# Who issues the first row loads, and where the next block is turned in the last stage

## The chip, the cores and the metric

The kernel runs on one core of a Trainium2 chip, written in Bass: the program of each engine is laid down by hand, and semaphores order them. The metric is the device time of one execution in microseconds, the median of several runs. One execution was also recorded with the hardware profiler, and every row below is from it.

## The reference

One layer of a language model with 32 sequences of 96 tokens, width 128, all in float32: token embedding with an additive attention, then an attention of 8 heads, then a mixture of experts with a feed-forward on top. The change touches the last part alone:

```python
h = _ln(x, ln1_g, ln1_b)                          # 3072 rows of 128
logits = (h @ Wr) @ codebook.T / TEMP             # 64 experts
vals, idx = top_k(softmax(logits), 2); w = vals / sum(vals)
eo_e = silu(h @ W1[e] + b1[e]) @ W2[e] + b2[e]     # 128 -> 512 -> 128, for the two chosen experts of a row
shared = (silu(h @ Ws1 + bs1) @ Ws2 + bs2) * 0.25
hmoe = sum_k w_k * eo_k + shared
f = silu(_ln(hmoe, ffln_g, ffln_b) @ Wf1 + bf1) @ Wf2 + bf2
out = x + hmoe + f
```

## The kernel before, in words

**The attention stages** (`in_turns`, up to about 665 us) go over 48 pairs of sequences. They leave the normalised rows transposed in SBUF (`hall`), and POOL scatters the rows by expert into a table in DRAM (`rows_dram`, semaphore `scat`). DVE then works out which page of that table and which expert each tile of 128 rows belongs to (`ttab`).

**The shared expert** has 12 blocks of 256 rows. Block j is `shared1(j)` on PE, `silu_shared(j)` on ACT (L643 to L654), `shared2(j)` on PE, `shared_rows(j)` on DVE. Blocks 0 to 7 run while the routing ends; blocks 8 to 11 come after the experts (`SHARED_LATE`).

**The experts' tiles**: 84 in this run, one after another, software pipelined by hand. For tile t: its rows are loaded to `hrow` (a ring of 8 in the memory of `prT`; `load_rows`, L700, issued by ACT), its expert's weights, 578 KB, to one of 16 slots of `arena` (`load_expert`, L414, issued by SyncE, SP for short). PE turns the rows (`tile_turn`), DVE scales them (`hb_affine`, tile `hbT`), PE does `expert1`, ACT the SiLU, PE `expert2`, DVE adds the bias (`eo_copy`, tile `gT`), POOL scatters the result to DRAM (`eo_dram`). The first 8 row loads stand on ACT between `silu_shared(4)` and `silu_shared(5)`; later ones follow the SiLU of each tile (`next_rows`). SP issues 16 weight loads at once; each further one waits for a tile's `eo`. After the 24th, SP issues one load of all of x back from DRAM, 3072 rows of 512 bytes (`res<-x_dram`, L431, by the helper of L354). DVE adds the last bias to it at tiles 13 to 16 (`add_fbf2`, L1201 to L1207).

**The last stage** goes over the 12 blocks again. On DVE, `mixture(j)` (L1240 to L1264) weighs the two experts' rows, takes mean and variance, has POOL do the root, and writes `fn` (in the memory of `gT`, L1263); `output(j)` (L1267 to L1273) adds the second product and the residue. DVE's order is written out:

```python
for j in range(NB):
    mixture(j)
    if j:
        output(j - 1)
```

On PE, `f_turn(j)` (L1659 to L1663) transposes `fn` of block j, `last1(j)` is the product with `Wf1`, `last2(j)` (L1675 to L1682) the one with `Wf2`. On ACT, `f_affine(j)` scales the transposed block to `fT` (memory of `prT`, L760) and `silu_last(j)` (L755) fills `fh`. `output(j)` waits for `f2`, the end of `last2(j)`; `f_turn(j)` waits for `fn`, the end of `mixture(j)`; `last1(j)` waits for `fT`.

Of the kernel before, what the change touches and what calls it, by code (L numbers as in the profile page):

```python
# [13 lines left out]
B, N, D = 32, 96, 128  # L14
# [6 lines left out]
E, DR, TOPK, DSH = 64, 64, 2, 256  # L21
SC2 = DSH // D
TILE = 128
SLOTS = 16
ROWS_AHEAD = 8
# [4 lines left out]
MAXT = FIXED + MOST * BLOCK  # L30
# [4 lines left out]
NB = NT // G  # L35
NBT = G * TILE
RELAY = BLOCK + 1
PAGES = E * T // TILE
# [3 lines left out]
DC = D + 1  # L42
NO_ID = 8192
SHARED_LATE = 4
QG = 4
SPLIT = 2
QM = N // (QG * SPLIT)
CQ = 3
CPB = QM // CQ
CH = G * CPB  # L50
CW = SPLIT * QG * CQ * N
TRING = 4
# [13 lines left out]
def known(value):  # L66

    return isinstance(value, int)
# [36 lines left out]
def program(nc, io, out):  # L105
    with ExitStack() as ctx:
        def sb(name, shape, dt=F32):
            return ctx.enter_context(nc.sbuf_tensor(name, shape, dt))
# [5 lines left out]
        rows_dram = nc.dram_tensor("rows_dram", ((PAGES + 1) * TILE, DC), F32).ap()  # L114
# [90 lines left out]
        hrow = [prT_all[:, r * DC:(r + 1) * DC] for r in range(ROWS_AHEAD)]  # L205
# [33 lines left out]
        ttab = sb("ttab", [1, 2 * MAXT + 2], I32)  # L239
# [50 lines left out]
        s_h, s_st = ([s[f"{n}{r}"] for r in range(ROWS_AHEAD)] for n in ("h", "st"))  # L290
# [6 lines left out]
        def gate(eng, sem, value):  # L297

            eng.wait_ge(sem, value)
            eng.sem_inc(s["gate"], 1)  # L300
# [6 lines left out]
        def number(t):  # L307

            return t if known(t) else t[0] * BLOCK + (FIXED + t[1])

        def of_ring(t, size):

            return (t if known(t) else FIXED + t[1]) % size
# [8 lines left out]
        def later(t, n):  # L322
            return t + n if t + n < FIXED else (0, t + n - FIXED)
# [10 lines left out]
        def tile_less(t, n):  # L334
# [4 lines left out]
                return (t[0], t[1] - n)  # L339
            return (t[0] - 1, t[1] - n + BLOCK) if not known(t[0]) or t[0] > 0 else FIXED + t[1] - n  # L340

        def of_pair(t, p):

            return t[:, bass.ds(p * G * TOPK, G * TOPK)]
# [7 lines left out]
        def _(sp):  # L352
# [61 lines left out]
            def load_expert(t):  # L414
                slot = of_ring(t, SLOTS)
                e = sp.value_load(ttab[0:1, bass.ds(number(t), 1)], min_val=0, max_val=E - 1)
                sp.dma_start(wslot[:, slot, :], io["wpack"][bass.ds(e, 1), :, :]).then_inc(s_w[slot], 16)
# [5 lines left out]
                    gate(sp, s["eo"], number(t) + 1)  # L423
                load_expert(later(t, SLOTS) if known(t) else (t[0] + 1, t[1]))

            for t in range(SLOTS):
                load_expert(t)
            for t in range(FIXED):
                if t == BLOCK:
# [147 lines left out]
        def _(act):  # L577
# [66 lines left out]
            def silu_shared(j):  # L644
                if j == 0:
                    act.wait_ge(s["filled"], 16 + 32 * FILLS)
                    act.preload_act_table(ACT.Silu)
                act.wait_ge(s["sh_ps"], j + 1)
                if j >= 2:
                    act.wait_ge(s["ys"], j - 1)  # L650
                for c in range(SC2):
                    last = act.activation(sh[:, j % 2, c, :], big[j % 2][:, c * NBT:(c + 1) * NBT], ACT.Silu,
                                          bias=bs1[:, c:c + 1])
                last.then_inc(s["sh"], 1)  # L654
# [42 lines left out]
            in_turns(act, body)  # L697


            def load_rows(t):  # L700
                r = of_ring(t, ROWS_AHEAD)
                page = act.value_load(ttab[0:1, bass.ds(number(t) + (MAXT + 2), 1)], min_val=0, max_val=PAGES)
                act.dma_start(hrow[r], rows_dram.rearrange("(t p) c -> t p c", p=TILE)[bass.ds(page, 1), :, :]
                             .rearrange("a p c -> (a p) c")).then_inc(s_h[r], 16)

            def next_rows(t):
                if known(t):
                    act.wait_ge(s["toff"], t + 1)
                else:
                    gate(act, s["toff"], number(t) + 1)  # L710
                load_rows(later(t, ROWS_AHEAD) if known(t) else (t[0] + 1, t[1]))

            for j in range(2, 5):
                silu_shared(j)
            act.wait_ge(s["scat"], 16 * TOPK * B)
            act.wait_ge(s["ttab"], 1)
            for t in range(ROWS_AHEAD):
                load_rows(t)
            for j in range(5, NB - SHARED_LATE):
                silu_shared(j)  # L720

            def silu(t):
                act.wait_ge(s["g1"], number(t) + 1)
                i, slot = of_ring(t, 2), of_ring(t, SLOTS)
                for c in range(FC):
                    last = act.activation(act_h[:, i, c * TILE:(c + 1) * TILE],  # L726
                                          big[i][:, c * TILE:(c + 1) * TILE], ACT.Silu,
                                          bias=wslot[:, slot, 2 * DFF + c:2 * DFF + c + 1])
                last.then_inc(s["silu"], 1)

            for t in range(FIXED):
                silu(t)
                next_rows(t)
# [6 lines left out]
            for r in range(BLOCK):  # L740
                silu((last, r))
            for j in range(NB - SHARED_LATE, NB):
                silu_shared(j)
# [31 lines left out]
        def _(dve):  # L775
# [64 lines left out]
            def add(p, c):  # L840
# [5 lines left out]
                    ring[c % TRING].rearrange("p (x m n) -> p x m n", m=CQ, n=N),  # L846
                    qv.unsqueeze(3).to_broadcast([D, SPLIT * QG, CQ, N]),
                    kv.unsqueeze(1).unsqueeze(1).to_broadcast([D, SPLIT * QG, CQ, N]), ALU.add)\
                    .then_inc(s["add"], 1)
# [215 lines left out]
            def shared_rows(j):  # L1065
                dve.wait_ge(s["ys"], j + 1)
                dve.scalar_tensor_tensor(ysh[:, j, :].rearrange("p (g d) -> p g d", g=G),
                                         [b_s, b_qk][j % 2][:, 0:NBT].rearrange("p (g d) -> p g d", g=G), SHARED,
                                         bs2q[:, :].unsqueeze(1).to_broadcast([128, G, D]), ALU.mult, ALU.add)\
                    .then_inc(s["ysh"], 1)  # L1070
# [105 lines left out]

            for j in range(2, NB - SHARED_LATE):
                shared_rows(j)
# [50 lines left out]

            for j in range(NB - SHARED_LATE, NB):  # L1230
                shared_rows(j)
# [52 lines left out]
        def _(pe):  # L1284
            pe.wait_ge(s["ld_a"], 16 * 5)

            def score(p, c):
# [5 lines left out]
                g, cc = c // CPB, c % CPB  # L1293
                t = ring[c % TRING].rearrange("p (s a m n) -> p s a m n", s=SPLIT, a=QG, m=CQ)
                for m in range(CQ):
                    line = QM * g + CQ * cc + m
                    for a in range(QG):
                        last = pe.matmul(b_s[32 * a:32 * a + 32, 0:SPLIT * N], apad[:, 31 - line:63 - line],  # L1298
# [198 lines left out]
            def shared1(j):  # L1497
                if j >= 2:
                    pe.wait_ge(s["sh"], j - 1)
                for c in range(SC2):  # L1500
                    last = pe.matmul(big[j % 2][:, c * NBT:(c + 1) * NBT], ws1[:, c * D:(c + 1) * D],  # L1501
                                     hall_t[:, j * NBT:(j + 1) * NBT], start=True, stop=True)
                last.then_inc(s["sh_ps"], 1)
# [82 lines left out]
            last.then_inc(s["trow"], 1)  # L1586
            for j in range(5, NB - SHARED_LATE):
                shared1(j)
                shared2(j - 1)
            shared2(NB - SHARED_LATE - 1)  # L1590

# [67 lines left out]
            def f_turn(j):  # L1659
                pe.wait_ge(s["fn"], j + 1)  # L1660
                for g in range(G):
                    last = pe.transpose(b_o[:, g * TILE:(g + 1) * TILE], fn[:, g, :], ident[:, :])
                last.then_inc(s["fT_ps"], 1)  # L1663

            def last1(j):
                pe.wait_ge(s["fT"], j + 1)
                if not (known(j) and j == 0):
                    pe.wait_ge(s["fa"], FC * j)
                for c in range(FC):
                    last = pe.matmul(big[c // 2][:, (c % 2) * NBT:(c % 2 + 1) * NBT], wf1[:, c * D:(c + 1) * D],  # L1670
                                     fT[:, :], start=True, stop=True)
                    if c % 2:
                        last.then_inc(s["f1"], 1)

            def last2(j):  # L1675
                if not (known(j) and j == 0):
                    pe.wait_ge(s["of"], j)
                for c in range(FC):
                    pe.wait_ge(s["fa"], FC * j + c + 1)
                    for g in range(G):  # L1680
                        last = pe.matmul([b_s, b_qk][g][:, 0:D], fh[:, c, g * TILE:(g + 1) * TILE], wf2[:, c, :],  # L1681
                                         start=(c == 0), stop=(c == FC - 1))  # L1682
                last.then_inc(s["f2"], 1)
# [10 lines left out]

            def step(j):
                last1(j - 1)
                last2(j - 1)
                f_turn(j)

            step(1)  # L1700
            with pe.Fori(2, NB) as j:
# [55 lines left out]
```

## Time and profile before

| | |
|---|---|
| median of 3 runs | 931.44 us (930.72 to 931.5) |
| the profiled execution | 933.18 us |
| its span, first to last instruction | 931.3 us |
| mean granted TensorE clock | 0.938 |
| PE busy | 794.0 us (85%) |
| DVE busy | 678.1 us (73%) |
| ACT busy | 641.2 us (69%) |
| POOL busy | 306.6 us (33%) |
| HBM read and written | 65.93 and 113.34 MB, 192 GB/s over the span |

Busy shares are averages over stages with different limits, so they don't say what one edit is worth. PE is busiest, but its stages near 668 us and after 877 us each have their own waits. The profile's chain of waits gives PE 29% of the span, DMA 2%, and ACT's queue 1%. In every view, times are counted from the span's start, and a name such as `big<-hbT,arena` reads as the tile written and the tiles read, without buffer numbers.

### The profile page before, as it was taken

How to read it: one execution, taken by the hardware profiler on the slowest of the kernel's cores; microseconds unless marked ns; L12 is line 12 of the kernel's file. 1: busy time of each engine (PE TensorE's matmuls, PEld its weight loads, DVE VectorE, ACT ScalarE, POOL GpSimd, SP SyncE). 2: the span in 40 equal slices, each digit the busy share in tenths (PEclk: the TensorE clock that was granted, in tenths of full speed). 3: DMA queues.
4: the chain of work that ended last, by engine and by line, in shares of the span. 5: the costliest groups of instructions: out<-in, count | busy, mean ns of one | idle time of the engine just before them, and what ended most of it. 6: DMA issues, size and time to landing. Idle time of an engine off the chain costs nothing. (4 is left out here: it accounts for less than half of the span.)

```text
span 931.3 us, 22653 instructions
## 1 busy us (share of the span) xinstructions
PE 794.0 (85%) x7286; PEld 611.9 (66%) x7286; DVE 678.1 (73%) x2213; ACT 641.2 (69%) x1450; POOL 306.6 (33%) x382
## 2 busy tenths in 40 slices
PE   2166899989989889889889899997686999999687
PEld 1144566766656567557656666675486999999576
DVE  4287898999999998999999999564323434443675
ACT  3356798888888987888888888664143556665444
POOL 6700021232342333223223323444223455554111
PEclk9677899999999989999999999997889999999899
DMA  8407898889889889879779789880399998694400
GB/s 193 61 4 160 187 204 190 181 197 207 190 192 207 189 191 206 192 171 207 164 176 207 168 179 205 187 187 16 114 403 368 315 372 316 224 359 146 140 29 28
DMA packets 82300, 177.70 MB, mean 191 GB/s; under 512 B 8244, under 2 KB 35339, under 8 KB 82240
## 3 DMA queue, kind: packets, MB, share of 16 engines
q1 hardware_dynamic: 64384, 163.48, 70.0%
q0 software_dynamic: 5760, 7.92, 3.3%
q10 hardware_dynamic: 12096, 5.55, 2.2%
q8 instruction: 32, 0.52, 0.2%
q14 instruction: 28, 0.23, 0.1%
HBM read 65.93 MB, written 113.34 MB: 192 GB/s over the span
## 5 line engine op out<-in xcount | busy, mean ns | idle before, releaser
L845 DVE TENSOR_TENSOR arena<-qT,b_qk 128x2304 f32<-128x2304 f32 x128 | 323.4, 2540 | 1.7 <-DVE v_bias L871 0.3
L583 ACT ACTIVATE arena<-arena 128x2304 f32<-128x2304 f32 x128 | 271.4, 2120 | 40.5 <-DVE arena L845 39.6
L1298 PE MATMUL b_s<-arena,apad 128*32 128x192 f32 x3072 | 164.4, 352 | 30.5 <-ACT p L592 24.1
L1298 PEld LDWEIGHTS b_s<-arena,apad 128*32 128x32 f32 x3072 | 92.0, 115 | 90.0 <-issue 26.9
L726 ACT ACTIVATE act_h<-big,arena 128x128 f32<-128x128 f32 x336 | 96.1, 369 | 77.3 <-PE big L1615 77.3
L511 POOL TENSOR_TENSOR kept<-kept,rs 96x384 f32<-96x384 f32 x64 | 52.7, 824 | 227.6 <-DVE rs L995 227.6
L557 POOL DMA_INDIRECT eo_dram<-gT,toff x84 | 82.4, 981 | 109.9 <-DVE gT L1193 106.3
L626 ACT ACTIVATE kept<-kept,mx 96x96 f32<-96x96 f32 x256 | 92.5, 366 | 25.9 <-DVE mx L988 25.9
L1615 PE MATMUL big<-hbT,arena 128*128 128x128 f32 x672 | 90.3, 278 | 8.5 <-DVE hbT L1182 8.5
L1615 PEld LDWEIGHTS big<-hbT,arena 128*128 128x128 f32 x672 | 82.9, 194 | 9.1 <-DVE hbT L1182 8.0
L1182 DVE TENSOR_SCALAR hbT<-b_t,cols 128x128 f32<-128x128 f32 x84 | 34.3, 409 | 60.1 <-PE b_t L1608 60.1
L1465 PEld LDWEIGHTS b_o<-vv,prT 96*96 96x96 f32 x512 | 62.9, 169 | 13.6 <-issue 13.6
L1465 PE MATMUL b_o<-vv,prT 96*96 96x128 f32 x512 | 70.5, 283 | 0.0
L529 POOL DMA_INDIRECT rows_dram<-rows_now,slot_now x64 | 61.5, 961 | 19.7 <-issue 15.4
L1425 PE MATMUL big<-kept,xaT 128*96 128x512 f32 x128 | 66.1, 600 | 0.0
L988 DVE CUSTOM_DVE_ANT_0 kept<-big,mask 96x96 f32<-96x96 f32 x256 | 49.0, 249 | 21.0 <-PE big L1440 18.8
L501 POOL TENSOR_TENSOR rstd_x<-ve_x,neghalf 96x2 f32<-96x2 f32 x32 | 22.9, 717 | 121.3 <-DVE ve_x L920 121.3
L1440 PE MATMUL big<-gT,xaT 128*96 128x384 f32 x128 | 54.0, 504 | 1.6 <-DVE mx L988 1.5
L626 ACT ACTIVATION_READ_ACCUMULATOR kept<-kept,mx 96x1 f32 x256 | 49.0, 191 | 0.0
L1415 PE MATMUL big<-xaT,kept 128*128 128x192 f32 x256 | 48.0, 333 | 0.4 <-ACT xaT L611 0.4
L632 ACT ACTIVATE prT<-big 96x384 f32<-96x384 f32 x64 | 30.8, 481 | 21.8 <-PE big L1452 21.7
L1626 PE MATMUL b_qk<-arena,act_h 128*128 128x128 f32 x336 | 45.3, 279 | 0.3 <-ACT act_h L726 0.3
(205 smaller groups left out, 1437.4 us busy)
## 6 DMA issues: line engine op xcount, KB each, us to landing
rows_dram<-act_h SPq DMA_DIRECT2D x32, 3096.0 KB
arena<-in_wpack SPq DMA_DIRECT2D x84, 578.0 KB, 6.5
prT<-rows_dram ACTq DMA_DIRECT2D x84, 64.5 KB, 6.2
arena<-eo_dram SPq DMA_DIRECT2D x4, 512.0 KB, 7.2
x_dram<-res SPq DMA_DIRECT2D x16, 96.0 KB, 2.2
out<-of SPq DMA_DIRECT2D x12, 128.0 KB, 1.8
eo_dram<-gT,toff POOLq DMA_INDIRECT x84, 5.4
rows_dram<-rows_now,slot_now POOLq DMA_INDIRECT x64, 9.7
```

The lines of the kernel that those rows point to most:

```text
L511: pool.tensor_tensor(v, v, rs2[:, 4 * k:4 * k + 4].unsqueeze(2).to_broadcast([N, 4, N]), ALU.mult).then_inc(s["pn"], 1)
L529: pool.indirect_dma_start(rows_dram, bass.IndirectOffsetOnAxis(ap=slot_now[:, j:j + 1].bitcast(U32), axis=0), rows_now[:, j, :], None, bou ...
L557: pool.indirect_dma_start(eo_dram, bass.IndirectOffsetOnAxis(ap=toff[:, r:r + 1].bitcast(U32), axis=0), eo[r], None, bounds_check=TOPK * T ...
L583: act.activation(v, v, ACT.Tanh).then_inc(s["tanh"], 1)
L626: last = act.activation(pr[:, j, :], pr[:, j, :], ACT.Exp, bias=mx2[:, j:j + 1], scale=-1.0, accum_out=es2[:, j:j + 1])
L726: last = act.activation(act_h[:, i, c * TILE:(c + 1) * TILE], big[i][:, c * TILE:(c + 1) * TILE], ACT.Silu, bias=wslot[:, slot, 2 * DFF + ...
L845: dve.tensor_tensor(ring[c % TRING].rearrange("p (x m n) -> p x m n", m=CQ, n=N), qv.unsqueeze(3).to_broadcast([D, SPLIT * QG, CQ, N]), kv ...
L1298: last = pe.matmul(b_s[32 * a:32 * a + 32, 0:SPLIT * N], apad[:, 31 - line:63 - line], t[:, :, a, m, :], start=(line == 0), stop=(line == ...
L1425: pe.matmul(BANK_V[k][0:N, :], xaT[:, g * N:(g + 1) * N], vo[:, (k % 2) * 512:(k % 2 + 1) * 512], start=True, stop=True).then_inc(s["hv"], 1)
L1440: pe.matmul(BANK_S[k][0:N, 0:4 * N], xaT[:, g * N:(g + 1) * N], gT[:, h:h + 4, g * N:(g + 1) * N], start=True, stop=True).then_inc(s["s2"], 1)
L1465: last = pe.matmul(p_o[:, g, :], prT[:, g * H + h, :], vv[:, g, h * D:(h + 1) * D], start=False, stop=(k == 3 and h == H - 1))
L1615: last = pe.matmul(big[of_ring(t, 2)][:, c * TILE:(c + 1) * TILE], wslot[:, slot, c * D:(c + 1) * D], hbT[:, of_ring(t, 2), :], start=True ...
```

## The change

The eight first row loads go from ACT to SP. SP issues three weight loads, waits for `scat`, issues rows 0 and 1, and then one load of weights and one of rows in turn, until row 7; the other weights follow. ACT's shared blocks 2 to 7 run without a break. In the last stage, `f_turn(j)` moves ahead of `last2(j-1)`.

```diff
+ROWS_FIRST = 3
...
+        def load_rows(eng, t):
+            r = of_ring(t, ROWS_AHEAD)
+            page = eng.value_load(ttab[0:1, bass.ds(number(t) + (MAXT + 2), 1)], min_val=0, max_val=PAGES)
+            eng.dma_start(hrow[r], rows_dram.rearrange("(t p) c -> t p c", p=TILE)[bass.ds(page, 1), :, :]
+                         .rearrange("a p c -> (a p) c")).then_inc(s_h[r], 16)
...
-            for t in range(SLOTS):
+            for t in range(ROWS_FIRST):
+                load_expert(t)
+            sp.wait_ge(s["scat"], 16 * TOPK * B)
+            load_rows(sp, 0)
+            for t in range(1, ROWS_AHEAD):
+                load_rows(sp, t)
+                load_expert(t + ROWS_FIRST - 1)
+            for t in range(ROWS_AHEAD + ROWS_FIRST - 1, SLOTS):
                 load_expert(t)
...
-            for j in range(2, 5):
-                silu_shared(j)
-            act.wait_ge(s["scat"], 16 * TOPK * B)
-            act.wait_ge(s["ttab"], 1)
-            for t in range(ROWS_AHEAD):
-                load_rows(t)
-            for j in range(5, NB - SHARED_LATE):
+            for j in range(2, NB - SHARED_LATE):
                 silu_shared(j)
...
             def step(j):
                 last1(j - 1)
+                f_turn(j)
                 last2(j - 1)
-                f_turn(j)
```

The order of instructions, first on SP after the attention stages, before. Here `arena<-in_wpack` is a load of weights, and `TENSOR_LOAD` and `ISA` read the expert's number and form the address:

```order
L416 TENSOR_LOAD ttab [waits s_ttab]
L416 ISA x2
L417 ISA
L417 DMA arena<-in_wpack 128x1156
L416 TENSOR_LOAD ttab
```

and now, from the third load of weights on, where `prT<-rows_dram` is a load of rows:

```order
L424 DMA arena<-in_wpack 128x1156
L345 TENSOR_LOAD ttab [waits s_scat]
L345 ISA x2
L346 ISA
L346 DMA prT<-rows_dram 128x129
L345 TENSOR_LOAD ttab
L345 ISA x2
L346 ISA
L346 DMA prT<-rows_dram 128x129
L423 TENSOR_LOAD ttab
```

Each load of rows brings the same four instructions as a load of weights, and one wait, for `scat`, stands ahead of the first.

On PE, one round of the last stage's loop, before (`big<-prT,wf` is `last1`, `b_s<-wf,vv` and `b_qk<-wf,vv` are `last2`, `b_o<-ident,gT` is `f_turn`):

```order
L1668 ISA [waits s_fT]
L1670 MATMUL big<-prT,wf 128x256 [waits s_fa]
L1670 MATMUL big<-prT,wf 128x256 x3
L1679 REGISTER_ALU [waits s_of]
L1681 MATMUL b_s<-wf,vv 128x128 [waits s_fa]
L1681 MATMUL b_qk<-wf,vv 128x128
...
L1662 MATMUL b_o<-ident,gT 128x128 [waits s_fn]
L1662 MATMUL b_o<-ident,gT 128x128
```

and now:

```order
L1670 ISA [waits s_fT]
L1672 MATMUL big<-prT,wf 128x256 [waits s_fa]
L1672 MATMUL big<-prT,wf 128x256 x3
L1662 REGISTER_ALU
L1664 MATMUL b_o<-ident,gT 128x128 [waits s_fn]
L1664 MATMUL b_o<-ident,gT 128x128
L1681 REGISTER_ALU [waits s_of]
L1683 MATMUL b_s<-wf,vv 128x128 [waits s_fa]
L1683 MATMUL b_qk<-wf,vv 128x128
```

The transposes and their wait for `fn` stand ahead of the eight products of `last2` (two of them are shown); DVE's order is as before.

## Rows read from the trace of the kernel before

**Rows 1.** The chain that ended last, 620 to 725 us: start, length, what

```profile
665.08 2.20 DMA rows_dram<-rows_now,slot_now
...
703.51 14.75 DMA res<-x_dram
```

**Rows 2.** Timeline of ACT, 655 to 722: start, length, what, [idle before <- releaser]

```profile
668.20 7.73 ACTq L703 DMA_DIRECT2D prT<-rows_dram  x8
```

**Rows 3.** Timeline of PE, 655 to 722

```profile
667.16 1.03 PE L1501 MATMUL big<-hall,ws 128*128 128x256 f32 x4
676.93 2.08 PE L1511 MATMUL b_qk<-ws,act_h 128*128 128x128 f32 x8 [8.74 <-ACT act_h L652]
...
683.50 0.27 PE L1608 MATMUL b_t<-ident,prT 128*128 128x128 f32 x1
684.70 1.13 PE L1615 MATMUL big<-hbT,arena 128*128 128x128 f32 x8 [0.93 <-DVE hbT L1182]
```

**Rows 4.** Timeline of DVE, 655 to 722

```profile
710.84 0.29 DVE L1193 TENSOR_TENSOR gT<-b_qk,arena 128x128 f32<-128x128 f32 x1 [0.42 <-PE b_qk L1626]
718.28 1.10 DVE L1207 TENSOR_TENSOR res<-res,row_fbf 128x256 f32<-128x256 f32 x3 [7.15 <-DMA res<-x_dram]
```

**Rows 5.** Timeline of SP's queue, 655 to 722; the second row from 674 to 677 alone

```profile
667.01 36.29 SPq L417 DMA_DIRECT2D arena<-in_wpack  x24
674.97 2.53 SPq L417 DMA_DIRECT2D arena<-in_wpack  x3
703.51 0.89 SPq L354 DMA_DIRECT2D res<-x_dram  x1
```

**Rows 6.** Window: stretch, length, busy us (instructions) of each engine, PE clock, DMA share, GB/s

```profile
688.00:700.00 12.00, 12.00 (x110) 12.00 (x109) 4.79 (x20) 7.49 (x28) 5.73 (x6) 1.00 1.04 401
```

**Rows 7.** Timeline of all engines, 872 to 900: one round of the last stage

```profile
877.34 1.99 PE L1670 MATMUL big<-prT,wf 128*128 128x256 f32 x8 [0.73 <-ACT prT L760]
...
879.17 0.39 PE L1681 MATMUL b_s<-wf,vv 128*128 128x128 f32 x2
...
880.12 0.60 DVE L1263 TENSOR_SCALAR gT<-hm,fmv,frstd 128x128 f32<-128x128 f32 x2 [0.59 <-POOL frstd L570]
...
880.95 0.38 PE L1662 MATMUL b_o<-ident,gT 128*128 128x128 f32 x2
881.15 0.29 DVE L1272 TENSOR_TENSOR of<-b_s,vv 128x128 f32<-128x128 f32 x1 [0.42 <-PE b_qk L1681]
...
884.85 0.60 DVE L1263 TENSOR_SCALAR gT<-hm,fmv,frstd 128x128 f32<-128x128 f32 x2 [0.59 <-POOL frstd L570]
```

**Rows 8.** All issues on weights' tile `arena` by SP, 660 to 735

```profile
DMA to landing us min/median/max: 3.7/8.8/14.4
```

**Rows 9.** DMA issues, 670 to 684: count, KB each, median us to landing

```profile
prT<-rows_dram ACTq DMA_DIRECT2D x6, 64.5 KB, 6.2
```

**Rows 10.** Timeline, 840 to 873 and (last row) 872 to 900: the last stage begins

```profile
869.04 0.60 DVE L1263 TENSOR_SCALAR gT<-hm,fmv,frstd 128x128 f32<-128x128 f32 x2 [0.62 <-POOL frstd L570]
...
869.79 0.66 PE L1662 MATMUL b_o<-ident,gT 128*128 128x128 f32 x2 [5.21 <-DVE gT L1263]
...
874.44 0.39 PE L1681 MATMUL b_s<-wf,vv 128*128 128x128 f32 x2
```

**Rows 11.** Timeline, 918 to 932: the last stage ends

```profile
922.65 0.60 DVE L1263 TENSOR_SCALAR gT<-hm,fmv,frstd 128x128 f32<-128x128 f32 x2 [0.59 <-POOL frstd L570]
...
924.51 1.99 PE L1670 MATMUL big<-prT,wf 128*128 128x256 f32 x8 [0.66 <-ACT prT L760]
```

**Rows 12.** Windows, columns as in rows 6: two gaps of PE, each with what followed

```profile
90.90:93.50 2.60, 0.00 (x0) 0.00 (x0) 2.60 (x6) 2.58 (x3) 0.00 (x0) 1.00 0.95 233
93.60:96.10 2.50, 2.50 (x50) 1.47 (x50) 2.50 (x5) 1.93 (x1) 0.70 (x1) 1.00 0.95 200
...
124.90:126.60 1.70, 0.00 (x0) 0.00 (x0) 1.70 (x1) 1.70 (x3) 0.00 (x0) 1.00 0.98 226
126.70:130.00 3.30, 3.19 (x30) 1.95 (x30) 3.30 (x13) 3.30 (x10) 1.48 (x2) 0.50 0.98 209
```

More of the change, by code:

```diff
@@ L697, in _ @@
             in_turns(act, body)
[L700 to L704, printed above, removed]
             def next_rows(t):
@@ L710, in next_rows @@
                     gate(act, s["toff"], number(t) + 1)
-                load_rows(later(t, ROWS_AHEAD) if known(t) else (t[0] + 1, t[1]))
-            for j in range(2, 5):
-                silu_shared(j)
-            act.wait_ge(s["scat"], 16 * TOPK * B)
-            act.wait_ge(s["ttab"], 1)
-            for t in range(ROWS_AHEAD):
-                load_rows(t)
-            for j in range(5, NB - SHARED_LATE):
+                load_rows(act, later(t, ROWS_AHEAD) if known(t) else (t[0] + 1, t[1]))
+            for j in range(2, NB - SHARED_LATE):
                 silu_shared(j)
```

## The prediction

> **What bounds the kernel now.** I read the chain of waits first, for the two stretches the diff touches, then the engines' timelines there, then the windows with DMA share and granted clock.
>
> *Around 667 us* (from the routing stage to the experts' tiles) the chain runs through ACT's queue [rows 1]: ACT issues eight row loads one after another in 7.73 us [rows 2], and the SiLU of shared block 5, which stands behind them, is late. PE finishes `shared1(6)` at 667.16 + 1.03 = 668.19, does nothing for 8.74 us, and starts the first tile's `expert1` at 684.70 [rows 3]. That is the gap which the first part of the change goes for.
>
> A second gap follows. DVE adds the final bias to x at tile 13 and waits 7.15 us for the load of x from DRAM [rows 4]; the chain shows that load with 14.75 us from its issue at 703.51 to landing [rows 1]. SP issued it behind 24 loads of expert weights [rows 5], on the same queue. Were the DMA engines idle meanwhile? No: from 688 to 700 their busy share is 1.04, at 401 GB/s [rows 6]. So x lands when all bytes ahead of it are through: this stretch is bound by DMA, and PE's early or late start does not move that.
>
> *The last stage* has a round of 4.73 us per block, from one end of `fn` to the next: 880.12 + 0.60 = 880.72 and 884.85 + 0.60 = 885.45 [rows 7]. PE does `last1` (877.34 to 879.17, 1.8 us), `last2` (879.17 to 880.95, 1.78 us), turns the next block (two transposes, about 0.22 us at the 0.11 us spacing of `last2`'s 16 matmuls), and waits 0.73 us for ACT's affine. DVE does `output` and `mixture` one after another: from the start of `output` at 881.15 to the end of the next `fn` at 885.45 is 4.30 us; it then waits 0.42 us for `last2`. Both engines are nearly full, and they overlap: `fn` of the next block (done 880.72) is made **while** PE is in `last2` of the block before.
>
> **Part 1, the row loads.** Removed from ACT: 7.73 us of issue. The shared blocks 5 to 7 run on from 668.2; here they took from 676.93 to the first tile's transpose at 683.50 [rows 3], 6.6 us, so at that pace they end by 675. Added to SP: eight issues. SP's pace is (2.53 - 0.33)/2 = 1.10 us an issue [rows 5], taking 0.33 as one issue's own time, so row 0 goes out fourth, at about 667.0 + 3 x 1.10 + 0.2 = 670.5, and lands 3.7 to 6.2 us later: the fastest load of weights on SP's queue took 3.7 [rows 8], a row load on ACT's 6.2 [rows 9]; no row shows one on SP's. With 1.2 us from transpose to `expert1` [rows 3] the tiles start at about 675 to 678 instead of 684.7: 7 to 9.6 us earlier. The wait for `scat` that moves to SP costs nothing: the last scatter lands at 665.08 + 2.20 = 667.28 [rows 1], three issues before SP comes to it.
>
> What then? Tile 13's bias came 711.1 - 684.7 = 26.4 us after the start [rows 3, 4]; now that is 701 to 704. The load of x stands behind the same 24 weights, now with the eight rows in the same queue: 32 issues x 1.10 = 35 us, so it goes out at about 702 against 703.5. With DMA full, it lands at 718 as before. And DMA is a little less full: from the fourth issue on, weights leave every second slot, 642.5 KB per 2.2 us, about 300 GB/s against 400 [rows 6], for 14 us; ACT's later rows and POOL's stores, which come earlier now, fill part of that. Bounds: 1.5 us sooner (issue time) and 3.5 us later (14 us x a quarter). I take **+2 us**: nearer the upper end, since bytes and not issue time decided here [rows 6]. The 7 to 10 us won at 668 reappear as a longer wait of DVE at tile 13, 16 to 19 us instead of 7.15. After it nothing differs: the 16 slots limit in either kernel how far the weights run ahead.
>
> **Part 2, the order in the last stage.** No instruction is added. `f_turn(j)` now stands before `last2(j-1)` in PE's queue, and it waits for `fn(j)`. Behind the waiting transpose stands `last2(j-1)`; for that waits DVE's `output(j-1)`, and behind `output(j-1)` in DVE's queue stands `mixture(j+1)`, which makes `fn(j+1)`. So the overlap above is gone and the round becomes one serial loop:
> - end of `fn` to first transpose: 869.79 - (869.04 + 0.60) = 0.15 [rows 10]
> - two transposes: 0.22 [rows 7]
> - start of `last2` to start of `output`: 881.15 - 879.17 = 1.98 [rows 7]
> - `output` and `mixture` to the end of the next `fn`: 4.30 [rows 7]
>
> Sum 6.65 us against 4.73: **+1.92 us a round**. What it wins, the 0.73 us of waiting for the affine, is hidden now and worth nothing, since PE no longer sets the round. The first rounds: `fn(1)` is done while PE is still in the slow `last1(0)`, `last2(0)` began at 874.44 [rows 10] and now begins 0.22 later. Nine rounds follow from `fn(2)` to `fn(11)`: 9 x 1.92 = 17.3. At the end `last1(11)` began 924.51 - (922.65 + 0.60) = 1.26 after `fn(11)` [rows 11] and now begins after transposes and `last2(10)`, 0.15 + 0.22 + 1.78 = 2.15: +0.89. Together 0.22 + 17.3 + 0.89 = **+18.4 us**, at the full clock.
>
> The clock. PE now works 1.78 + 1.78 + 0.22 = 3.78 us of 6.65 and idles 2.87 us in one piece. In this trace, stretches of 2.6 us with no PE work were once followed by a granted clock of 1.00, while a gap of 1.7 us in another place was followed by 0.50 (1.2 of 2.4 GHz) for over 3 us [rows 12]. So the price lies between 0 and, if transposes and `last2` run wholly at half, 0.22 + 1.78 = 2.0 us a block. Slow `last1` is free (the idle covers it), and slow work shortens the idle and so lets the clock rise again. I take the middle, 1.0 us for ten blocks: **+10 us**. [...]
>
> **Sum.** The profiled execution took 933.18 us, 1.74 above the median of 931.44. 933.18 + 2 + 18.4 + 10 = 963.6; at the median 961.8, so **962 us**.
>
> **Rivals.**
> - *The clock stays full* in the last stage: 931.4 + 2 + 18.4 = 952. For it the 2.6 us row; against it the 1.7 us row [rows 12]. 14%.
> - *Half clock in every block's transposes and `last2`*: 931.4 + 2 + 18.4 + 20 = 972. For it, every block's idle is of the same length; against it, work at half fills the round to 8.65 us and leaves little idle. 12%. [...]
> - *The gain of part 1 survives*: x lands earlier by the full 9.6 us, because the queue and not the DMA engines held it. 931.4 - 9.6 + 28.4 = 950. Against it the full DMA share [rows 6]. 9%.
> - *Faster*: the transposes never wait for `fn`, so that the 0.73 us of PE's wait for the affine fall away in ten rounds and the round is PE's own work, 4.0 us: 931.4 + 2 - 7.3 = 926. The point from which it decides: `fn(j)` must be done when `last1(j-1)` ends, 1.8 us into PE's round. It was done 880.72 - 877.34 = 3.4 us in [rows 7], and DVE cannot run ahead, since `output` sits between two mixtures. 4%.
>
> **How the numbers follow.** My forecast has 60%; 1% is left. What a measurement here can tell from no change is 0.2%, 1.9 us. All cases but the last are slower by 18 us or more: slower 95%, same 1%, faster 4%. The range reaches from 949 (full clock, x sooner by 1.5 us) to 973 (half in every block): it leaves out the faster rival and the tails.
>
> **What would show it.** Right: PE's gap at 668 shrinks to under 3 us, the first `expert1` starts by 678, DVE's wait for x grows beyond 14 us and ends at 717 to 722, the last stage's round is 6.6 to 8.7 us, DVE waits there for `last2` over 2 us a round and PE for `fn`, with a granted clock of 0.6 to 0.9. Wrong: a round under 5 us, x landing before 712, or a last stage at 1.00 throughout.

## The result, and the profile after

The change made the kernel **slower: 955.86 us** (954.96 to 957.57) against 930.72 (930.3 to 932.79) for the kernel before, run beside it on the same chip, 8 runs of each. The ratio is 1.0269, with a 95% interval from 1.0258 to 1.028, so about 25.1 us. Forecast were 962 us, from 949 to 973, and slower with a chance of 95%: sign and range held, the point is 6 us too high.

The profiled execution took 956.09 us; its page begins with the span and the engines' busy time:

```profile
span 954.2 us, 22652 instructions
...
PE 796.1 (83%) x7286; PEld 613.0 (64%) x7286; DVE 678.5 (71%) x2213; ACT 640.7 (67%) x1450; POOL 306.4 (32%) x382
```

No engine has more work to speak of: PE had 794.0 us before. The 22.9 us by which the spans differ are waits, in the two stretches that the change touches. In this execution SP issued its first load of weights 1.61 us sooner than in the one before (665.40 against 667.01 [rows 5]), a difference that arose ahead of anything changed, and that issue comes anywhere from 662.92 to 667.13 in the traces of this case, so I count from it.

**Around 667 us.** SP's queue, 655 to 735 (start, length, what; the rows between 669 and 685 alternate, one load each, as the one shown):

```profile
665.40 3.34 SPq L424 DMA_DIRECT2D arena<-in_wpack  x3
669.51 1.42 SPq L346 DMA_DIRECT2D prT<-rows_dram  x2
...
682.61 0.33 SPq L424 DMA_DIRECT2D arena<-in_wpack  x1
...
684.80 16.39 SPq L424 DMA_DIRECT2D arena<-in_wpack  x15
701.40 0.87 SPq L361 DMA_DIRECT2D res<-x_dram  x1
```

PE's timeline of the same stretch:

```profile
669.26 1.16 PE L1513 MATMUL b_qk<-ws,act_h 128*128 128x128 f32 x8
674.30 0.33 PE L1610 MATMUL b_t<-ident,prT 128*128 128x128 f32 x1 [3.88 <-DMA prT<-rows_dram]
675.33 2.05 PE L1617 MATMUL big<-hbT,arena 128*128 128x128 f32 x8 [0.71 <-DVE hbT L1184]
...
721.22 2.08 PE L1617 MATMUL big<-hbT,arena 128*128 128x128 f32 x8 [15.27 <-DVE hbT L1184]
```

and DVE's row at tile 13, with the chain's rows for the load of row 0 and for the load of x:

```profile
719.75 1.09 DVE L1209 TENSOR_TENSOR res<-res,row_fbf 128x256 f32<-128x256 f32 x3 [15.37 <-DMA res<-x_dram]
```

```profile
669.51 4.75 DMA prT<-rows_dram
...
701.40 18.32 DMA res<-x_dram
```

The tiles start 675.33 - 665.40 = 9.9 us after the first load of weights, against 684.70 - 667.01 = 17.7 before [rows 3, 5]: 7.8 us won. PE's 8.74 us of idle time [rows 3] became 3.88, now for row 0 of the table, 4.75 us from issue to landing. But the load of x lands 701.40 + 18.32 - 665.40 = 54.3 us after the first weights, against 703.51 + 14.75 - 667.01 = 51.25 [rows 1, 5], 3.1 us later, and DVE's wait for it grew from 7.15 [rows 4] to 15.37 us. The last stage's first `fn` comes 870.69 - 665.40 = 205.3 us after the first weights, before 869.04 - 667.01 = 202.0 [rows 5, 10]. **Part 1 costs 3.3 us.**

**The last stage**, one round at the full clock, all engines, 889 to 899:

```profile
890.34 0.60 DVE L1265 TENSOR_SCALAR gT<-hm,fmv,frstd 128x128 f32<-128x128 f32 x2 [0.59 <-POOL frstd L584]
891.00 0.44 PE L1664 MATMUL b_o<-ident,gT 128*128 128x128 f32 x2 [2.67 <-DVE gT L1265]
...
893.07 1.89 PE L1672 MATMUL big<-prT,wf 128*128 128x256 f32 x8
893.27 0.29 DVE L1274 TENSOR_TENSOR of<-b_s,vv 128x128 f32<-128x128 f32 x1 [2.32 <-PE b_qk L1683]
...
896.98 0.60 DVE L1265 TENSOR_SCALAR gT<-hm,fmv,frstd 128x128 f32<-128x128 f32 x2 [0.59 <-POOL frstd L584]
```

PE waits 2.67 us for `fn`, DVE 2.32 us for `last2`: each waits for the other, and of PE's work only `last1` still overlaps with DVE's. The affine's 0.73 us [rows 7] are gone, and worth nothing. Read round from `fn` to `fn`, this one is 6.64 us against 4.73 before [rows 7].

Two of the rounds are longer. DVE's `fn` rows from the second block on, and the one after the longer stretch at the end:

```profile
874.51 0.60 DVE L1265 TENSOR_SCALAR gT<-hm,fmv,frstd 128x128 f32<-128x128 f32 x2 [0.59 <-POOL frstd L584]
882.09 0.60 DVE L1265 TENSOR_SCALAR gT<-hm,fmv,frstd 128x128 f32<-128x128 f32 x2 [0.59 <-POOL frstd L584]
890.34 0.60 DVE L1265 TENSOR_SCALAR gT<-hm,fmv,frstd 128x128 f32<-128x128 f32 x2 [0.59 <-POOL frstd L584]
...
916.85 0.60 DVE L1265 TENSOR_SCALAR gT<-hm,fmv,frstd 128x128 f32<-128x128 f32 x2 [0.59 <-POOL frstd L584]
924.84 0.60 DVE L1265 TENSOR_SCALAR gT<-hm,fmv,frstd 128x128 f32<-128x128 f32 x2 [0.59 <-POOL frstd L584]
...
944.70 0.60 DVE L1265 TENSOR_SCALAR gT<-hm,fmv,frstd 128x128 f32<-128x128 f32 x2 [0.59 <-POOL frstd L584]
```

The windows show why (stretch, length, busy us of PE, PEld, DVE, ACT, POOL, then the granted clock, DMA share and GB/s):

```profile
882.85:886.25 3.40, 3.40 (x17) 3.40 (x18) 0.00 (x0) 0.56 (x1) 0.00 (x0) 0.50 0.00 0
886.30:916.90 30.60, 17.85 (x115) 15.07 (x113) 16.74 (x69) 10.66 (x24) 4.00 (x5) 1.00 0.07 21
917.00:920.40 3.40, 2.90 (x14) 2.90 (x15) 0.45 (x2) 0.56 (x1) 0.00 (x0) 0.50 0.00 0
920.50:945.00 24.50, 14.19 (x92) 11.96 (x90) 13.52 (x56) 8.41 (x19) 3.20 (x4) 1.00 0.07 21
```

In these two rounds the transposes and most of `last2` run at a granted clock of 0.50 (1.2 GHz); behind the same wait of PE in the other eight rounds, at 1.00 (2.4 GHz). The rounds of 8.25 (882.09 to 890.34) and 7.99 us exceed 6.62 by 1.63 and 1.37, so the half clock cost 3.0 us. From `fn(2)` to `fn(11)` the stage took 62.61 us, against 42.53 before [rows 7, 11], +20.1, of which 17.1 are nine times 1.90. The start adds 0.3, the end (954.2 - 944.70 against 931.3 - 922.65 [rows 11]) 0.85. **Part 2 costs 21.25 us**, and 3.3 + 21.25 = 24.5 of the 25.1.

### The profile page after: what moved, and what is told of

It is laid out like the page before. It is cut to its first block and busy times, and to the rows that moved or that the text cites. A ratio compares the mean times of both kernels' runs of the same rounds, so it can differ in the third digit from the quotient of the medians.

```text
span 954.2 us, 22652 instructions
## 1 busy us (share of the span) xinstructions
PE 796.1 (83%) x7286; PEld 613.0 (64%) x7286; DVE 678.5 (71%) x2213; ACT 640.7 (67%) x1450; POOL 306.4 (32%) x382
## 5 line engine op out<-in xcount | busy, mean ns | idle before, releaser
L1300 PE MATMUL b_s<-arena,apad 128*32 128x192 f32 x3072 | 165.7, 354 | 30.2 <-ACT p L606 24.3
L1617 PE MATMUL big<-hbT,arena 128*128 128x128 f32 x672 | 92.4, 282 | 16.5 <-DVE hbT L1184 16.5
L1467 PEld LDWEIGHTS b_o<-vv,prT 96*96 96x96 f32 x512 | 62.8, 169 | 13.9 <-issue 13.9
L515 POOL TENSOR_TENSOR rstd_x<-ve_x,neghalf 96x2 f32<-96x2 f32 x32 | 22.9, 717 | 121.1 <-DVE ve_x L922 121.1
```

The source lines that it names most:

```text
L1467: last = pe.matmul(p_o[:, g, :], prT[:, g * H + h, :], vv[:, g, h * D:(h + 1) * D], start=False, stop=(k == 3 and h == H - 1))
L1617: last = pe.matmul(big[of_ring(t, 2)][:, c * TILE:(c + 1) * TILE], wslot[:, slot, c * D:(c + 1) * D], hbT[:, of_ring(t, 2), :], start=True ...
```

## The experiments

All are timed in 5 rounds beside the kernel before, on one chip for the runs of one batch; its median there was 930.96 to 931.56 us. Ratios carry 95% intervals, and a gain or loss in us is the ratio's, times that median.

### Each part alone

Part 1 alone is the changed kernel with the old order on PE; part 2 alone the kernel before with the new one:

```diff
 # part 1 alone
                 last1(j - 1)
-                f_turn(j)
                 last2(j - 1)
+                f_turn(j)
```

> The eight row loads on SP as in the change, the last stage as before. Theory (the load of x takes the gain back): 934 us, +3, since in the changed kernel's trace the last stage begins 3.3 us later once the earlier arrival at the first weights is taken off; the tiles start 7 to 8 us earlier and DVE waits about 15 us for x at tile 13. Rival (the gain of part 1 survives and the whole loss comes from the last stage): 922 to 924 us.

> The next block turned between the two products, the row loads as before. Theory (one serial loop of 6.6 us a round, and the half clock in two rounds only): 952 us, +21, with rounds of 6.6 us but for one to three of about 8. Rival (the two parts work on one another, so that the losses do not add): anything off 952 by over 3 us.

Part 1 alone took 935.64 us, ratio 1.0041 (1.0028 to 1.0054), so +3.8 us. Part 2 alone took 952.67, ratio 1.0222 (1.0209 to 1.0236), +20.7 us. Together they give 24.5, the change's 25.1 within the intervals: the parts add, and the rival by which part 1's gain survives falls. In part 1 alone DVE waits 15.70 us for x; in part 2 alone the rounds are 6.62 us but for the first (7.47) and two of about 8 (8.22 and 7.95).

### Does PE's idle time bring the half clock?

```diff
                 last1(j - 1)
+                for _ in range(4):
+                    pe.matmul(b_t[:, 0:NBT], ident[:, :], wf1[:, 0:NBT], start=True, stop=True)
                 f_turn(j)
```

> The changed kernel with four further products of 128x256 per block, on data that lies in SBUF and into a PSUM bank that nobody reads, between the first product and the transposes, so that PE's 2.67 us of waiting for fn are mostly filled. Theory (in the rounds of about 8 us PE's idle time lowered the clock): no round at half clock, all rounds 6.6 us, 953 us against the changed kernel's 956. Rival (the filling stands in the way of the transposes, or the clock falls for another reason): 956 us or more, rounds of 8 us still there.

954.71 us, ratio 1.0251 (1.0237 to 1.0266): too near the changed kernel's to tell apart by time. DVE's `fn` rows of this run, and the first filling and the wait behind the second on PE, show two effects:

```profile
874.47 0.60 DVE L1265 TENSOR_SCALAR gT<-hm,fmv,frstd 128x128 f32<-128x128 f32 x2 [0.59 <-POOL frstd L584]
883.91 0.60 DVE L1265 TENSOR_SCALAR gT<-hm,fmv,frstd 128x128 f32<-128x128 f32 x2 [0.59 <-POOL frstd L584]
890.53 0.60 DVE L1265 TENSOR_SCALAR gT<-hm,fmv,frstd 128x128 f32<-128x128 f32 x2 [0.59 <-POOL frstd L584]
...
943.54 0.60 DVE L1265 TENSOR_SCALAR gT<-hm,fmv,frstd 128x128 f32<-128x128 f32 x2 [0.59 <-POOL frstd L584]
```

```profile
876.27 1.89 PE L1700 MATMUL b_t<-wf,ident 128*128 128x256 f32 x8
...
884.56 0.44 PE L1664 MATMUL b_o<-ident,gT 128*128 128x128 f32 x2 [0.94 <-DVE gT L1265]
```

From 883.91 to 943.54 nine rounds take 59.63 us, 6.63 each: no half clock is left, with PE's wait for `fn` down from 2.67 to 0.94 us. But the first round took 9.44 us instead of 7.58. There `last1(0)` runs at half clock, as in the changed kernel, and ends after `fn(1)` is done (874.47 + 0.60), so PE has no wait to fill. The four products, at the full clock themselves (1.89 us), stood in the way. So I left them out of that round alone:

```diff
+                if not known(j):
                     for _ in range(4):
```

> As the filled run before, but without the filling in the first round, which ran at half clock there and cost 1.9 us. Theory (the half clock costs the changed kernel 3.0 us in two rounds, and PE's idle time brings it): all rounds from the second at 6.62 us, first round 7.5 us, 955.9 - 3.0 = 953 us, ratio 1.024. Rival (the clock falls all the same, now in other rounds): a round near 8 us is still there, 955 us or more.

954.16 us (951.44 to 954.48), ratio 1.0231 (1.0209 to 1.0254), below the change's interval (1.0258 to 1.028). (It is `last1(0)` that runs at half clock in the first round, not the filling.) From the first `fn` (868.91) to the last (940.25) it took 71.34 us, the changed kernel 74.01: 2.7 us, near the 3.0. With the wait filled, no half clock is left in the nine rounds: the idle time brings it, and its price is about 3 us, not 10. The idle time alone doesn't say which rounds it hits.

### Where did part 1's gain go?

DVE's addition of the last bias to x is needed only in the last stage. It is moved to tiles 30 to 33, first in the kernel before, then together with part 1:

```diff
-                if RELAY + 4 <= t < RELAY + 8:
-                    add_fbf2(t - RELAY - 4)
+                if LATE <= t < LATE + 4:           # LATE = 30
+                    add_fbf2(t - LATE)
```

> The kernel before, but DVE adds the last bias to x at tiles 30 to 33 instead of 13 to 16, so that it does not wait for the load of x. Theory (DVE's 7.15 us of waiting at tile 13 stop the tiles and cost their full length): 924 us, -7. Rival (DMA is full there, so the weights of the next tiles come later instead, and the wait moves to PE): 929 to 931 us, with new waits of expert1 for arena after tile 13.

> Part 1 (the eight row loads on SP) and the last bias at tiles 30 to 33; the last stage as before. Theory (part 1 does gain 7 to 8 us at the tiles' start, and the wait for x at tile 13 took them away): with that wait gone the gain comes through, 922.4 - 7.5 = 915 us. Rival (bytes ahead of the tiles bound this stretch whoever waits, so an earlier start only moves the wait to the weights): 921 to 926 us, no better than the late bias alone.

Late bias alone: 922.39 us, ratio 0.9906 (0.9886 to 0.9925), -8.8 us. With part 1: 917.57, ratio 0.9851 (0.9836 to 0.9866), -13.9. One window of the kernel before, and the same with the late bias (columns as above):

```profile
710.00:720.00 10.00, 2.94 (x26) 2.75 (x25) 2.43 (x10) 2.12 (x8) 1.95 (x2) 0.86 1.06 342
720.00:740.00 20.00, 20.00 (x162) 20.00 (x163) 9.64 (x36) 10.29 (x36) 9.10 (x9) 0.90 0.89 298
```

```profile
710.00:720.00 10.00, 10.00 (x92) 10.00 (x92) 4.20 (x17) 6.22 (x23) 5.40 (x6) 1.00 1.05 358
720.00:740.00 20.00, 20.00 (x182) 20.00 (x181) 7.91 (x31) 11.84 (x42) 10.20 (x11) 1.00 1.04 402
```

DMA is as full in both (1.06 and 1.05), yet PE works all 10 us of the second, where it had 2.94 in the first: its rows there show no wait for weights, so those had landed in time. Only x was late, and only DVE asked for it. The rival, by which the wait moves to the weights, falls. The late bias wins more than the 7.15 us of waiting; the clock, 0.90 after the wait and 1.00 without it, is part of that. So the wait at tile 13 is the sink of part 1's gain; with it gone, part 1 turns from +3.8 to about -5 us (expected: -7.5).

Not all of the 7 to 8 us came through. PE's rows of part 1 with the late bias, 672 to 684:

```profile
673.85 0.33 PE L1611 MATMUL b_t<-ident,prT 128*128 128x128 f32 x1 [3.43 <-DMA prT<-rows_dram]
674.88 2.05 PE L1618 MATMUL big<-hbT,arena 128*128 128x128 f32 x8 [0.71 <-DVE hbT L1185]
...
677.64 2.08 PE L1618 MATMUL big<-hbT,arena 128*128 128x128 f32 x8 [0.50 <-DVE hbT L1185]
```

The first tiles' `expert1` takes 2.05 and 2.08 us, against 1.13 before [rows 3]: after the gap of 3.43 us they run at half clock. Counted from the first weights, the tiles begin 8.3 us sooner than with the late bias alone, the last stage only 5.5 sooner.

### Opening the serial loop

The loop of part 2 closes because `output(j-1)` stands on DVE between two mixtures. Here `output(j-2)` goes into `mixture(j)`, where DVE waits for POOL's root, with a third buffer for the residue (`rh`); once with PE's old order, once with the new:

```diff
-            def mixture(j):
+            def mixture(j, between=None):
...
+                if between is not None:
+                    output(between)
                 dve.wait_ge(s["frstd"], j + 1)
...
-                mixture(j)
-                if j:
-                    output(j - 1)
+                mixture(j, j - 2 if j > 1 else None)
+            output(NB - 2)
```

> The kernel before with only DVE's order changed in the last stage: output(j-2) inside mixture(j), in DVE's 0.59 us of waiting for POOL's root, with a third buffer for the residue. PE's order as before. Theory (before, PE's own loop with its 0.73 us of waiting for the affine sets the round): no change, 931 us, round 4.7 us. Rival (DVE's 4.3 us set the round): 926 us, round about 4.2 us.

> Part 2 (the next block turned between the two products) together with DVE's output(j-2) inside mixture(j). Theory (part 2 loses only because output stands between two mixtures, which closes a serial loop; opened, the round is PE's own work without the wait for the affine): round 3.8 to 4.0 us, 931 - 10 x 0.8 + 0.9 = 924 us. Rival (f_turn ahead of last2 costs by itself, by the clock or by the wait for fn): round above 4.7 us, 931 us or more.

With the old order on PE: 931.86 us, ratio 1.0001 (0.999 to 1.0013), no change. Two rows of it:

```profile
884.87 0.59 DVE L1265 TENSOR_SCALAR gT<-hm,fmv,frstd 128x128 f32<-128x128 f32 x2
885.37 1.99 PE L1671 MATMUL big<-prT,wf 128*128 128x256 f32 x8 [0.73 <-ACT prT L760]
...
889.59 0.59 DVE L1265 TENSOR_SCALAR gT<-hm,fmv,frstd 128x128 f32<-128x128 f32 x2
```

DVE no longer waits before `fn`, but PE still waits 0.73 us for the affine, and the round stays at 4.72. With the new order: **921.23 us**, ratio 0.9888 (0.9873 to 0.9903), -10.4 us:

```profile
886.46 0.60 DVE L1265 TENSOR_SCALAR gT<-hm,fmv,frstd 128x128 f32<-128x128 f32 x2 [0.16 <-POOL frstd L570]
...
887.34 0.38 PE L1663 MATMUL b_o<-ident,gT 128*128 128x128 f32 x2
...
889.34 1.89 PE L1671 MATMUL big<-prT,wf 128*128 128x256 f32 x8
...
890.27 0.60 DVE L1265 TENSOR_SCALAR gT<-hm,fmv,frstd 128x128 f32<-128x128 f32 x2 [0.19 <-POOL frstd L570]
```

The round is 3.81 us, PE has no wait in it, and `f_turn` finds `fn` ready. The same edit of PE that cost 20.7 us wins 10.4 once DVE's order goes with it; neither does anything good alone.

### All together, and the gap before the first tile

The changed kernel with the late bias and the new place of `output`:

> The changed kernel with both repairs: the last bias at tiles 30 to 33, and output(j-2) inside mixture(j). Theory (the two stretches add): 931.3 - 16 - 7 = 908 us. Rival (part 1's gain does not come through): 915 us or more.

**906.92 us**, ratio 0.9738 (0.9724 to 0.9752), -24.4 us: the stretches add, 13.9 + 10.4 = 24.3. Two further edits go for the gap before tile 0, one by rows that leave sooner, one by work for PE in it:

```diff
-ROWS_FIRST = 3
+ROWS_FIRST = 1
```

> The changed kernel with both repairs, and SP issues rows 0 and 1 after one load of weights instead of three. Theory (the first tile waits for row 0, and for nothing else): row 0 goes out about 2 us sooner, PE's gap of 3.1 us before the first tile's transpose shrinks to about 1 us; 907 - 2 = 905 us, and up to 2 us less still if the first two tiles then run at the full clock. Rival (the weights of the first tiles, now later in the queue, take over): 907 us, expert1 waits for arena.

```diff
+            for _ in range(6):
+                pe.matmul(b_o[:, 0:NBT], ident[:, :], wf1[:, 0:NBT], start=True, stop=True)
             tile_turn(0)
```

> The changed kernel with both repairs, and six products of 128x256 on data at hand, into a PSUM bank that nobody reads, ahead of the first tile's transpose, in PE's gap of 3.1 us. Theory (the gap costs a second time, since the first two tiles after it run at half clock): expert1 of tiles 0 and 1 takes 1.1 us instead of 2.05, 907 - 2 = 905 us. Rival (the clock falls there in any case, or the filling delays the transpose): 907 us or more.

Rows sooner: 909.23 us, ratio 0.9769 (0.9751 to 0.9788), not better. The gap is gone and the first tiles run at the full clock, but the weights are late instead; PE's rows:

```profile
671.37 1.13 PE L1619 MATMUL big<-hbT,arena 128*128 128x128 f32 x8 [0.93 <-DVE hbT L1185]
...
678.02 1.13 PE L1619 MATMUL big<-hbT,arena 128*128 128x128 f32 x8 [0.79 <-DMA arena<-in_wpack]
...
723.87 1.13 PE L1619 MATMUL big<-hbT,arena 128*128 128x128 f32 x8 [2.05 <-DMA arena<-in_wpack]
```

The rival's mechanism is there: `expert1` waits for weights. The last of these waits is for the first weights that SP issued after x; the chain and SP's queue show that load, 702.70 to its landing 21.03 us later, and 14.72 us of that in its issue alone:

```profile
702.70 21.03 DMA arena<-in_wpack
```

```profile
702.70 14.72 SPq L425 DMA_DIRECT2D arena<-in_wpack  x1
```

The waits do not explain the medians, though: in the profiled executions this kernel reaches the last stage 186.9 us after the first weights, that with three loads first 187.9, so it is sooner there, not later. The medians' difference of 2.3 us stays open; the two intervals just touch.

Gap filled: 905.51 us, ratio 0.9731 (0.9714 to 0.9749), an interval that overlaps the one of 906.92. The rows show the mechanism:

```profile
669.42 2.76 PE L1645 MATMUL b_o<-wf,ident 128*128 128x256 f32 x12
672.74 0.33 PE L1612 MATMUL b_t<-ident,prT 128*128 128x128 f32 x1 [0.56 <-DMA prT<-rows_dram]
673.78 1.13 PE L1619 MATMUL big<-hbT,arena 128*128 128x128 f32 x8 [0.71 <-DVE hbT L1185]
```

`expert1` of the first tile is back at 1.13 us although row 0 comes no sooner, and the last stage begins 185.4 us after the first weights instead of 187.9. The time alone doesn't show a gain.

## Why the prediction was right, and where not

- **Part 1, the tiles' start.** Forecast 7 to 9.6 us sooner (its own terms, 670.5 + 3.7 or 6.2 + 1.2, give 6.8 to 9.3); measured 7.8. One step failed: the shared blocks were to run "6.6 us, so at that pace they end by 675". Those 6.6 us in the kernel before were read after the 8.74 us gap, most of them at a granted clock of 0.50 (677 to 682); without the gap the same work ended 669.26 + 1.16 - 665.40 = 5.0 us after the first weights, not 8. So PE's gap shrank to 3.88 us and not "under 3", and the first two tiles fell to half clock behind it, which ate over 2 us of the lead: DVE's wait for x came out at 15.37 us, not "16 to 19".
- **Part 1, the load of x.** Forecast +2 us, within -1.5 and +3.5; measured +3.3 in the traces and +3.8 (2.6 to 5.0) alone. The rate of the DMA falls while rows alternate with weights, as forecast; the windows, first before, then after:

```profile
676.00:692.00 16.00, 13.64 (x87) 12.84 (x88) 4.10 (x15) 6.41 (x21) 1.38 (x2) 0.78 1.03 407
```

```profile
676.00:692.00 16.00, 15.50 (x118) 15.10 (x118) 5.04 (x20) 8.01 (x28) 4.92 (x5) 0.83 0.99 332
```

  16 us at 75 GB/s less are 1.2 MB, or 2.9 us at 407 GB/s: the 3.1 us by which x lands later. From the first weights to the landing of x nearly the same bytes pass in both, 18.8 and 18.5 MB, at 367 and 341 GB/s. "A little less full" is not it, though: the engines' busy share stayed near 1 (1.03 and 0.99), and in these 16 us they moved 2610 packets for 5.32 MB, before 2334 for 6.51. Whether the smaller packets or the shorter queue (a load of weights landed a median 5.8 us after its issue, before 10.3) set the rate, no run here shows. The issue of x came 36.0 us after the first weights (forecast 35), before 36.5: eight more issues, but SP waited 0.2 us for tiles ahead of it, before 10.7. The term belonged near its upper bound. "This stretch is bound by DMA" was too wide: the landing of x was, the tiles were not, as the late bias shows.
- **Part 2, the serial loop.** Forecast 6.65 us a round, 6.62 measured; 18.4 us for the stage at the full clock, 21.25 - 3.0 = 18.25 measured. This is the bulk of the change, and it came out term by term (start 0.22 and 0.3, end 0.89 and 0.85). That `output` between two mixtures closes the loop was shown by taking it out.
- **The clock: the step that failed.** The term was mis-sized: "I take the middle, 1.0 us for ten blocks: +10 us" measured 3.0. The bounds per block, 0 and 2.0, were right (1.63 and 1.37 in the two rounds hit), but a middle of an either-or is a value that no round has: eight of ten rounds were at 1.00 with the same 2.67 us of idle time. Most of the 6 us by which the point missed is this term (7 too much here, 1.3 too little in part 1). The stage's granted clock from 875 to 945 was 0.94, not "0.6 to 0.9". The two misses partly cancel, and the range, 949 (by its own terms 948.3) to 973, held because it had room for a clock term from 0 to 20 us, not because the share of rounds was foreseen.
- **The rivals.** "The clock stays full" (952) was nearer than the forecast itself to what ran. Half clock in every block (972) fell. The Trainium skill, "TensorE: Matmul & The Clock Gate", section "HAM oscillation — how this bites in real kernels", tells of a loop whose wait is longer than its burst of matmuls, and in which every burst starts cold. In this loop the wait, 2.67 us, is shorter than the work of a round, 6.62 - 2.67 = 3.95 us, and the low clock came in two rounds of ten: the section's case is not this one. "Faster" (926) fell for the reason given, DVE cannot run ahead; with that reason removed, the round went to 3.81 us, and the stage won 10.4 us: 3.0 in the first two rounds, 8.2 in the nine others, less 0.8 at the end. The rival's 4.0 us a round and 7.3 in all were too small a gain.

## What to carry to other kernels

In a queue that runs in order, look at what stands behind a wait on **both** engines before moving it: PE's transposes ahead of `last2` close a loop or open one, by where DVE has its `output`, and here neither edit is worth anything without the other. Time won at the start of a stretch can be lost at the next fixed date in it, as at tile 13; find who is waiting for that date, and whether they need it there, since moving the consumer may be worth more than the whole edit (8.8 us here, by one condition). And take a pace only from rows at the clock that the changed kernel will have.

## What the runs showed of the hardware that was not expected

- Equal idle times of PE need not have equal results. In the last stage, 2.67 us of idle time were followed by a granted clock of 0.50 in two rounds and of 1.00 in eight. What picks the rounds stays open. With the wait filled down to 0.94 us it happened in none of nine. Nor is the longer gap the worse one: in PE's timeline of the kernel before, the two gaps of [rows 12] are 2.72 us, followed by 1.00, and 1.93 us, followed by 0.50.
- Filling is free only where there is a wait to fill: four products of 128x256 cost nothing in nine rounds with 2.67 us of waiting, and 1.86 us in the one round where slow work ahead had used the wait up.
- The issue behind the load of x, with its 3072 rows, is slow. SP issues 1.1 us apart [rows 5], at 0.33 us each; the load of weights next behind x took 8.22 us in its issue in the kernel before, 12.65 in the changed kernel and 14.72 with the rows sooner. That the load ahead holds it is read from this place, which is the same in every trace (7.52 us or more); no run takes that load away. In the changed kernel no tile waited for these weights, with the rows sooner one did. The changed kernel's row:

```profile
703.06 12.65 SPq L424 DMA_DIRECT2D arena<-in_wpack  x1
```
